# Filling the q and k stacks and the shift rows from SBUF buffers instead of through DRAM, with loads and some events in new blocks

**Profile.** One profiled execution on the slowest core, in us unless ns is written; L12 is line 12 of the kernel. 1 busy time (PEld: TensorE's weight loads), 2 busy tenths in 40 slices (PEclk: granted clock), 3 DMA queues, 4 the chain that ended last, 5 costly groups with the idle time before them and its releaser, 6 DMA issues.

```text
span 1467.1 us, 16794 instructions
## 1 busy us (share of the span) xinstructions
PE 1356.3 (92%) x5600; PEld 521.5 (36%) x5600; DVE 909.6 (62%) x1062; ACT 918.5 (63%) x1298; POOL 166.6 (11%) x124
## 2 busy tenths in 40 slices
PE   3899799999989999999999999999999999989965
PEld 1333233433334343333334333333433333333332
DVE  4765565666656666766666666666666666666332
ACT  2266477575656757666676756667575666757742
POOL 5102011110101101010111101011010101000000
PEclk8799899999999999999999999999999999999986
DMA  8544546464563645445464644647454464722120
GB/s 212 146 111 136 111 138 142 121 132 125 141 120 128 154 134 127 130 137 123 142 153 124 134 119 133 128 133 155 128 129 128 132 129 118 151 86 78 50 82 15
DMA packets 111382, 183.83 MB, mean 125 GB/s; under 512 B 19488, under 2 KB 24624, under 8 KB 111168
## 3 DMA queue, kind: packets, MB, share of 16 engines
q1 hardware_dynamic: 82880, 131.36, 37.7%
q10 hardware_dynamic: 28416, 51.39, 11.9%
HBM read 121.84 MB, written 60.85 MB: 125 GB/s over the span
## 4 chain that ended last, share of the span: by engine, by line
PE 78%; DMA 11%; ACT 5%; DVE 3%; issue 2%; SPq 1%; POOL 0%; ACTq 0%; DVEq 0%; POOLq 0%
PE att L566 30%; PE spare L452 10%; PE ring L539 10%; PE spare L473 9%; PE ring L553 9%; DMA shift<-neg_max 6%; PE spare L479 5%; PE ring L490 2%; DMA q_stack<-shift 2%; PE spare L515 2%; ACT probs L615 1%; DVE row_max L906 1%; ACT probs L732 1%; DMA inv_dram<-dens 1%; SPq L302 1%
## 5 line engine op out<-in xcount | busy, mean ns | idle before, releaser
L906 DVE TENSOR_REDUCE row_max<-ring 128x2 f32<-128x1024 f32 x512 | 611.4, 1221 | 302.5 <-PE ring L553 298.7
L615 ACT ACTIVATE probs<-ring 128x1024 f32<-128x1024 f32 x512 | 505.9, 1022 | 141.2 <-PE ring L539 140.6
L566 PE MATMUL att<-probs,values 128*33 128x512 f32 x2048 | 514.8, 613 | 0.4
L539 PE MATMUL ring<-q_stack,k_stack 51*128 51x512 f32 x1024 | 229.9, 447 | 44.2 <-DMA q_stack<-shift 38.6
L553 PE MATMUL ring<-k_stack,q_stack 49*128 49x512 f32 x1024 | 231.8, 450 | 19.0 <-DMA q_stack<-parts_q 11.3
L566 PEld LDWEIGHTS att<-probs,values 128*33 128x33 f32 x2048 | 92.8, 110 | 233.4 <-issue 226.7
L539 PEld LDWEIGHTS ring<-q_stack,k_stack 51*128 51x128 f32 x1024 | 97.6, 187 | 171.1 <-DVE row_max L906 79.1
L553 PEld LDWEIGHTS ring<-k_stack,q_stack 49*128 49x128 f32 x1024 | 99.3, 190 | 126.7 <-issue 84.4
L479 PE MATMUL spare<-probs2T,values 128*128 128x512 f32 x256 | 127.7, 624 | 4.0 <-issue 2.3
L806 POOL TENSOR_TENSOR split_k<-split_k 128x512 fp32r<-128x512 f32 x32 | 40.7, 1273 | 659.4 <-ACT split_k L700 659.4
L691 ACT ACTIVATE raw<-att 128x512 f32<-128x512 f32 x128 | 77.5, 605 | 9.7 <-PE att L566 9.5
(11 more groups left out here) (78 smaller groups left out, 988.8 us busy)
## 6 DMA issues: line engine op xcount, KB each, us to landing
k_stack<-parts_k SPq DMA_DIRECT2D x192, 128.0 KB, 5.6
q_stack<-parts_q SPq DMA_DIRECT2D x192, 128.0 KB, 5.0
moments_dram<-raw SPq DMA_DIRECT2D x256, 66.0 KB
xs<-x_dram ACTq DMA_DIRECT2D x32, 512.0 KB, 4.9
parts_k<-split_k SPq DMA_DIRECT2D x32, 512.0 KB, 3.2
parts_q<-split_q SPq DMA_DIRECT2D x32, 512.0 KB, 4.4
ctx_v<-ctx_dram ACTq DMA_DIRECT2D x32, 512.0 KB, 4.2
ctx_k<-ctx_dram ACTq DMA_DIRECT2D x16, 512.0 KB, 3.6
```

Of the source, the lines that this page charges most:

```text
L539: last = nc.tensor.matmul(ps[:, a, :], k_stack[p][rows, h, kb * P:kb * P + P], q_stack[p][rows, h, :], start=True, stop=True)
L566: last = nc.tensor.matmul(att[STRIP * a:STRIP * a + COLS, :], values[p][:, kb, HALF * a + h, :], probs[h % 2][:, kb, a, :], start=(kb == 0 ...
L615: nc.scalar.activation(probs[h % 2][:, kb, :, :], slot("st", b, t), ACT.Exp, scale=SCALE).then_inc(exp_done.sem, 1)
L906: nc.vector.reduce_max(row_max[:, t // 16, :, t % 16], slot("mx", d, t), axis=AX.X).then_inc(max_done.sem, 2)
```

**Timings so far.**

- time, median of 3 (lowest to highest): 1478.04 us (1477.36 to 1483.51)
- the profiled execution: time, span: 1468.88 us, 1467.1 us
- TensorE matmul busy: 1356.3 us, 92%
- ScalarE busy: 918.5 us, 63%
- VectorE busy: 909.6 us, 62%
- GpSimd busy: 166.6 us, 11%
- mean granted TensorE clock: 0.955
- HBM read, written: 121.84 MB, 60.85 MB

**Computes.**

```python
# layer 0: cross attention of 16 heads (head size 16) over the context, per batch element
q = einsum('oc,bct->bot', Wq, x) + bq;  k = einsum('oc,bct->bot', Wk, kv) + bk
v = einsum('oc,bct->bot', Wv, kv) + bv
q, v: (b, h, t, d);  k: (b, h, d, t)
attn = softmax(where(kv_mask, einsum('bhqd,bhdk->bhqk', q / sqrt(16), k), -inf))
mean = einsum('bhqk,bhkd->bhqd', attn, v)
ex2 = einsum('bhqk,bhkd->bhqd', attn, v * v)
std = sqrt(relu(ex2 - mean * mean))
xn = masked_instance_norm(x, mask)              # over time, per channel
x = (xn * std + mean) * mask
# layer 1: single-head cross attention (size 32) of x over the same context, plus x
q = einsum('bcn,dc->bnd', x, Wq1) + bq1;  k, v likewise from the context
out = einsum('bcm,bnm->bcn', v, softmax(einsum('bnd,bdm->bnm', q, k))) + x
```

**Modification.** The DRAM buffers of the parts and of the maxima go, with the stores into them. Each stack load now reads the split buffer in SBUF directly, and each half of the shift rows is loaded by four transfers (two strips, two parts) out of neg_max. To make the rows fit, the output channels of the q and k projections are permuted in groups of 64 on the host (`spread`), so that a partition holds a channel of (d, head) instead of (head, d). The split buffers are rewritten only after the stack loads of the element before have landed, neg_max only after the shift loads. LEAD goes from 21 to 23, and loads, gathers and some statistics events move by one to three blocks.

```diff
--- before.py
+++ after.py
@@ -31,23 +31,26 @@
 assert len(UNITS) == BLOCKS and sum(UNITS) == STEPS
 
 
-LEAD = 21
+LEAD = 23
 
 AT = {
-    ("k", 0): -42, ("k", 1): -30, ("q", 0): -27, ("q", 1): -25, ("shift", 0): -4, ("shift", 1): 8, ("v", 0): -7,
+    ("k", 0): -39, ("k", 1): -30, ("q", 0): -27, ("q", 1): -25, ("shift", 0): -4, ("shift", 1): 8, ("v", 0): -7,
     ("v", 1): -6, ("k2", 0): 25, ("v2", 0): 33, ("v2", 1): 34, ("q2", 0): 40, ("s2", 0): 42, ("s2", 1): 43,
     ("s2", 2): 44, ("s2", 3): 45, ("t2", 0): 48, ("t2", 1): 50, ("o2", 0): 50, ("o2", 1): 53, "load q": -29,
-    "load k": -48, "load v": -10, "load x": 21, "load mask": 23, "load ctx 1": 16, "mask": 24, "x sums 0": 25,
-    "x sums 1": 28, "mean^2": 32, "sqrt": 36, "scale 0": 47, "result": 56, "v^2": -7, "mask x 0": 23,
-    "mask x 1": 24, "invert": 25, "stats": 29, "mean": 31, "ex2": 33, "var": 34, "x scale": 37, "x shift": 37,
-    "x mask": 39, "scale 1": 46, "store k": -30, "store q": -22, "store shift 0": -4, "store shift 1": 8,
-    "load shift 0": -2, "load shift 1": 10, "gather dens": 22, "gather mean": 26, "gather ex2": 24,
-    "store inv": 26, "load inv": 29,
+    "load k": -49, "load v": -10, "load x": 20, "load mask": 20, "load ctx 1": 16, "mask": 24, "x sums 0": 25,
+    "x sums 1": 28, "mean^2": 33, "sqrt": 36, "scale 0": 47, "result": 56, "v^2": -5, "mask x 0": 23,
+    "mask x 1": 24, "invert": 25, "stats": 29, "mean": 32, "ex2": 33, "var": 34, "x scale": 37, "x shift": 38,
+    "x mask": 39, "scale 1": 46, "load shift 0": -4, "load shift 1": 8, "gather dens": 23, "gather mean": 25,
+    "gather ex2": 24, "store inv": 25, "load inv": 29,
 }
 
-STACK_LOADS = {0: {-28: 1, -26: 1, -24: 2, -21: 2, -20: 3, -19: 3},
-               1: {-19: 1, -18: 1, -17: 1, -16: 2, -15: 1, -13: 1, -12: 2, -10: 1, -9: 1, -7: 1}}
+STACK_LOADS = {0: {-30: 2, -29: 1, -27: 1, -26: 1, -25: 1, -24: 2, -23: 2, -22: 1, -20: 1},
+               1: {-22: 2, -21: 1, -20: 3, -16: 1, -15: 1, -14: 1, -12: 1, -10: 1, -9: 1}}
 assert all(sum(_by.values()) == 4 * len(Q_PARTS) for _by in STACK_LOADS.values())
+
+assert all(AT[_e] >= AT["gather dens"] for _e in ("gather mean", "gather ex2"))
+
+assert all(AT[f"{_e} 0"] <= AT[f"{_e} 1"] for _e in ("mask x", "x sums"))
 BIG = {AT["t2", _n] % BLOCKS: ("t2", -(AT["t2", _n] // BLOCKS), _n) for _n in range(2)}
 
 SHIFTS = {AT["shift", _n] % BLOCKS: ("shift", -(AT["shift", _n] // BLOCKS), _n) for _n in range(2)}
@@ -130,10 +133,6 @@
     ALU, ACT, AX = mybir.AluOpType, mybir.ActivationFunctionType, mybir.AxisListType
 
 
-    parts_dram = [[nc.dram_tensor(f"parts_{n}{p}", (PARTS, C, T), fp32, kind="Internal").ap()
-                   for p in range(2)] for n in "qk"]
-    shift_dram = [[nc.dram_tensor(f"shift_{h}{p}", (PARTS, HALF * KB, P), fp32, kind="Internal").ap()
-                   for p in range(2)] for h in range(2)]
     moments_dram = [nc.dram_tensor(f"moments_dram{p}", (HEADS, COLS, T), fp32, kind="Internal").ap() for p in range(2)]
     inv_dram = nc.dram_tensor("inv_dram", (HEADS, T), fp32, kind="Internal").ap()
     maskrow_dram = nc.dram_tensor("maskrow", (B, T), fp32, kind="Internal").ap()
@@ -212,11 +211,9 @@
         xq_in, xr_in = Tally("xq_in", 16), Tally("xr_in", 16)
         ctxk_in, ctxv_in, ctx1_in = Tally("ctxk_in", 16), Tally("ctxv_in", 16), Tally("ctx1_in", 16)
         mask_in_ = Tally("mask_in_", 16)
-        parts_out = [Tally(f"parts_out_{n}", 32) for n in "qk"]
-        stack_in = [Tally(f"stack_in{h}", 16 * 4 * len(Q_PARTS)) for h in range(2)]
+        stack_in = [[Tally(f"stack_in_{n}{h}", 16 * 2 * len(Q_PARTS)) for h in range(2)] for n in "qk"]
         maskrow_in = [Tally(f"maskrow_in{h}", 32) for h in range(2)]
-        shift_out = [Tally(f"shift_out{h}", 16) for h in range(2)]
-        shift_in = [Tally(f"shift_in{h}", 32) for h in range(2)]
+        shift_in = [Tally(f"shift_in{h}", 32 * PARTS) for h in range(2)]
         moments_out = [Tally(f"moments_out{n}", 16 * HALF) for n in range(2)]
         mean_in, ex2_in, den_in = Tally("mean_in", 16 * 2), Tally("ex2_in", 16 * 2), Tally("den_in", 16)
         inv_out, inv_in = Tally("inv_out", 16), Tally("inv_in", 16 * CH)
@@ -283,9 +280,7 @@
                         sp.sem_inc(turns, 1)
                     sp.wait_ge(*made["st"].after(d - 2, 16 * half + 16))
                     sp.sem_inc(turns, 1)
-                    sp.wait_ge(*stack_in[half].after(d, 0))
-                    sp.sem_inc(turns, 1)
-                    sp.wait_ge(*parts_out[1].after(d, 32))
+                    sp.wait_ge(*stack_in[1][half].after(d, 0))
                 here = slice(half * HALF // 2, half * HALF // 2 + HALF // 2)
                 if first == 6:
                     sp.wait_ge(*maskrow_in[half].after(d, 0))
@@ -296,34 +291,25 @@
                 for load in range(first, first + count):
                     n, a, j = 1 - load // 6, load // 3 % 2, load % 3
                     if load == 6:
-                        sp.wait_ge(*parts_out[0].after(d, 32))
+                        sp.wait_ge(*stack_in[0][half].after(d, 0))
+                        sp.sem_inc(turns, 1)
                     stack, part = (q_stack, k_stack)[n][p], (Q_PARTS, K_PARTS)[n][j]
-                    row, ch = STRIP * a + D * j, P * a + P // 2 * half
+                    sp.wait_ge(*(rest_made if part else part1)[n].after(d, a + 1))
+                    row, ch = STRIP * a + D * j, P // 2 * half
                     sp.dma_start(stack[row:row + D, here, :].bitcast(fp32),
-                                 parts_dram[n][p][part, ch:ch + P // 2, :].rearrange("(h d) t -> d h t", d=D))\
-                        .then_inc(stack_in[half].sem, 16)
-
-            def store_shift(d, p, half):
+                                 splits[n][ch:ch + P // 2, a, part, :].bitcast(fp32)).then_inc(stack_in[n][half].sem, 16)
+
+            def load_shift(d, p, half):
                 sp.wait_ge(*neg2.after(d, half + 1))
-                sp.sem_inc(turns, 1)
-                sp.wait_ge(*shift_out[half].after(d, 0))
-                sp.dma_start(shift_dram[half][p].rearrange("s r i -> r s i"), neg_max[:, :, :].bitcast(fp32))\
-                    .then_inc(shift_out[half].sem, 16)
-
-            def load_shift(d, p, half):
-                sp.wait_ge(*shift_out[half].after(d, 16))
                 sp.sem_inc(turns, 1)
                 sp.wait_ge(*shift_in[half].after(d, 0))
                 for a in range(2):
-                    src = shift_dram[half][p][:, 16 * a:16 * a + 16, :]
-                    sp.dma_start(q_stack[p][STRIP * a + ROW_MAX:STRIP * a + ROWS, 4 * half:4 * half + 4, :].bitcast(fp32),
-                                 src.rearrange("s (h q) i -> s h (q i)", q=KB)).then_inc(shift_in[half].sem, 16)
-
-            def store_parts(n, d, p):
-                for half in range(2):
-                    sp.wait_ge(*rest_made[n].after(d, half + 1))
-                    sp.dma_start(parts_dram[n][p][:, half * P:half * P + P, :].rearrange("s p t -> p s t"),
-                                 splits[n][:, half, :, :].bitcast(fp32)).then_inc(parts_out[n].sem, 16)
+                    for s in range(PARTS):
+                        row = STRIP * a + ROW_MAX + s
+                        sp.dma_start(q_stack[p][row:row + 1, 4 * half:4 * half + 4, :].bitcast(fp32)
+                                     ,
+                                     neg_max[16 * a:16 * a + 16, s, :].bitcast(fp32))\
+                            .then_inc(shift_in[half].sem, 16)
 
             def store_moments(d, p, j):
 
@@ -383,11 +369,6 @@
                         d = due(b, m, when)
                         if d is not None:
                             load_shift(d, parity(p, when), half)
-                    for half in range(2):
-                        when = AT[f"store shift {half}"]
-                        d = due(b, m, when)
-                        if d is not None:
-                            store_shift(d, parity(p, when), half)
                     d = due(b, m, AT["load inv"])
                     if d is not None:
                         spread_inverses(d)
@@ -410,14 +391,6 @@
                     d = due(b, m, when)
                     if d is not None:
                         gather(d, parity(p, when), ex2, 1, ex2_in)
-                    when = AT["store q"]
-                    d = due(b, m, when)
-                    if d is not None:
-                        store_parts(0, d, parity(p, when))
-                    when = AT["store k"]
-                    d = due(b, m, when)
-                    if d is not None:
-                        store_parts(1, d, parity(p, when))
                     for half in range(2):
                         loaded = 0
                         for when, count in STACK_LOADS[half].items():
@@ -531,9 +504,9 @@
                 h, kb = divmod(t, KB)
                 ps = claim(b, "st", 0, t)
                 if t == 0:
-                    pe.wait_ge(*shift_in[0].after(b, 32))
```

(20 more changed lines are left out.)

**Effect.** The edit saved 3.9% of the run time.

The kernel after takes 1420.99 us (median of 4, 1416.44 to 1426.95), against 1477.7 us (median of 4) before: a ratio of 0.9614, 95% interval 0.9565 to 0.9663. That is 56.7 us faster, where 41 were forecast. The profiled executions lie nearer: 1468.88 us before, 1423.32 us after; the traces can account for that difference only.

The account below looks back on a forecast made before the run. TensorE was taken to bound the kernel, busy 1356 of 1467 us. 34 us of the shift wait plus 8 at the start, less 1 for LEAD 23, made 41 from 1478: 1437 us, between 1422 and 1456.

Parts of the forecast that it names:

- Its one large wait is the first scores matmul of a batch element: Steady state: TensorE's one large wait, at an element's first scores matmul for the shift rows, 38.6 us in 15 waits.
- The change takes the store hop out: Shift rows' chain: the store to DRAM, 5.78 us, goes; four issues and one landing end between 768 and 772.5.
- so nearly all of the wait goes: Steady state: with TensorE ready at 771.8, about 34 of the 38.6 us wait for the shift rows goes.
- DMA bandwidth that nothing waits for: Beyond the start's chain, the removed stores were said only to free DMA bandwidth nobody needs; no gain was counted.
- 34 of 38.6 us: Steady state: the gain counted for TensorE's wait for the shift rows, about 34 of its 38.6 us.
- I count 8 us: Start: two copies to DRAM, 3.03 and 6.33 us, vanish from the chain; k's loads stay ahead of q's; 8 us gained.
- The moved events change no work that TensorE does.: Steady state: loads, gathers and statistics events in new blocks leave TensorE's work the same; no time was counted.
- The rival: ScalarE stalls on the split buffers.: Split buffers held for stack loads: 3 us stalls on 16 elements, k and q; TensorE loses up to 96; slower 0.04.

**Why the prediction was wrong in size and only partly right in cause.**

**The main cause.** The change takes 57 us off (1477.7 to 1421.0 us) because two waits for small transfers go, TensorE's for the row maxima of an element's second half (38.6 to 2.1 us) and VectorE's for the inverse denominators of an earlier element (54.6 us to none), and because the half clock that followed TensorE's waits goes with them (26.8 us of TensorE's busy time). In the kernel before, both small transfers come while an element's bulk transfers still fill the queue. The stores of the q and k parts belong to this bulk, and the bulk begins late: SyncE waits 39.0 us (2.4 us an element) for the stores of the moments, at the gather of the denominators, and the bulk stands behind that wait in program order. VectorE's and SyncE's waits in the kernel before, and one element's transfers in order (start us, us, what; the gather, the first bulk store, the loads of the inverses, VectorE's mean, the load of the shift rows):

```profile
DVE mean L926 <- DMA inv_den<-inv_dram: 54.6, 14, 5.2
SPq L347 <- DMA moments_dram<-raw: 39.0, 16, 3.2
```

```profile
740.22 0.59 SPq L349 DMA_DIRECT2D dens<-moments_dram  x1
740.85 1.10 SPq L325 DMA_DIRECT2D parts_q<-split_q  x2
...
760.96 1.22 SPq L375 DMA_DIRECT2D inv_den<-inv_dram  x2
...
770.59 1.29 DVE L926 TENSOR_TENSOR mean<-mean,inv_den 128x512 f32<-128x512 f32 x2 [3.18 <-DMA inv_den<-inv_dram]
771.10 0.54 SPq L319 DMA_DIRECT2D q_stack<-shift  x2
```

The change does two things against this, and either alone takes nearly all of both waits away. With only the stacks loaded from SBUF, and so without their stores, 6.1 and 6.0 us of the two were left; the store of a second half's maxima then landed in 1.6 us in the median, 6.3 before. With only events moved (the gather one block on, behind the first bulk transfers; VectorE's mean one block later; others), LEAD left at 21 and every copy in DRAM kept, 4.0 us and none were left, and the kernel took 1419.0 us. So the SBUF path is not needed for the gain. The stacks from SBUF alone did not gain (1497.0 us), for a reason of their own: the gather's wait now holds up the loads that free the k buffer, so that ScalarE waited 100.2 us and TensorE 53.6 us behind it; with the gather moved one block on as well, that kernel took 1417.0 us. With everything through DRAM, neither the gather nor VectorE's mean was moved alone, so which of the moved events is sufficient there is argued from the timelines and not shown; moving the store of the inverses alone was not (1482.2 us).

**Point by point.**

1. *"Its one large wait is the first scores matmul of a batch element", for the shift rows.* The wait was the right one, the place was wrong. In before, the load of the inverses (block 7) is issued at 760.96 us and the maxima are written at 764.85 us, so this is block 8, the second half of the shift rows, awaited by the element's seventeenth scores. Had I placed it so, the inverses' loads in the same queue and VectorE's mean in block 9 would have been in view.
2. *"The change takes the store hop out", "so nearly all of the wait goes".* The wait went (38.6 to 2.1 us), but the hop was not what the time hung on. Taking out the hop alone gave 1444.7 us, since VectorE then stood 49.8 us for the inverses and TensorE 28.4 us for VectorE. Putting the hop back into the changed kernel gave 1426.0 us, its wait 5.0 us. This is the failed step in the cause: one chain was followed, and the second, which ended within a few us of it, was not. The prediction also held that the removed stores free "DMA bandwidth that nothing waits for". Two small transfers waited for it: with the stacks from SBUF alone, the wait for the shift rows fell from 38.6 to 6.1 us and that for the inverses from 54.6 to 6.0 us.
3. *"34 of 38.6 us", as the price of the wait.* The missing term is the clock, and it is the step of the sum that failed. TensorE's busy time between the first and the last maxima fell by 26.8 us with the same work, beside 24.1 us of idle time, since half clock came with a wait in 12 places between 200 and 1300 us and is found nowhere there now. In these 12 places 27.3 us were lost, so that such a wait cost its own length and 1.7 or 3.4 us more. The Trainium skill, in "TensorE: Matmul & The Clock Gate", Part 1, says that the array's clock is either 2.4 or 1.2 GHz and falls to the lower one by idleness; the rows agree, with 0.51 in the stretch behind 1.65 us of idle time.
4. *"I count 8 us", at the start.* Nothing came: TensorE begins the maxima at 34.4 us, 34.6 before, and the first maxima are negated 3.8 us later than before. The copies left the chain, but the loads of both stacks fill the same time: the last q load of the first half takes 9.49 us to land, 6.60 before. TensorE's granted clock over the first 60 us was 0.72, against 0.80.
5. *"The moved events change no work that TensorE does."* True of the work, and the wrong question: they change what SyncE issues in which order and when VectorE asks for it, and alone, with LEAD left at 21, they give the whole gain (1419.0 us).
6. *The rival: ScalarE stalls on the split buffers.* It is real; as a rival it was priced too high, and the sum had nothing for it. ScalarE waits 57 us for stack loads, 20.4 of them at the start; TensorE loses about 13 us more than before, not 96. With the k projection three blocks later the kernel took 1405.3 us against 1421.0. So the sum by the traces is 36.5 us of the wait, 26.8 of clock, less 13.1 for this stall and 5.1 at the start and the end: 45.1 of the 45.8 us between the two spans. That the forecast's 41 us lie near this is luck: the clock was left out, the 8 us at the start did not come, and the stall, at nothing in the sum, cost 13. The rest, up to the 56.7 us of the medians, lies in executions that were not profiled.

**The parts do not add.** The stacks alone are slower than before (1497.0 us), the moves with LEAD 23 too (1553.7, since the maxima's matmuls of LEAD 23 wait 87.5 us for stacks that still come through DRAM), and together they take 1426.0, with the shift rows still through DRAM. Each takes away nearly all of both waits of before and brings one of its own, which the other takes away: early stack loads make LEAD 23 possible, and the moved gather lets the split buffers go in time.

The Trainium skill, in "DMA: Bandwidth & Descriptors", "Queues, rings and completion order", says that SyncE's transfers share one row of rings on the 16 DMA engines, and that each engine takes its descriptors in ring order. The trace agrees: the small store of a second half's shift rows took 6.3 us in the median behind the loads of the inverses and of the stacks, and 2.5 us in the changed kernel with that store put back, where the stack stores were gone.

Not settled: the unprofiled executions of before are up to 15 us longer than the profiled one (1468.88), and no trace shows where. The granted clock goes with it: of 13 later executions of this kernel the shortest, 1463.1 us, had a mean of 0.957 and the longest, 1481.1 us, one of 0.946.

**What to carry to other kernels.**

When a wait is to go, look for the next one that ends within a few us of it: taking out one hop of a transfer gave 33 us, and moving events, with every copy left in DRAM, gave the whole gain. In a queue issued in program order, a wait placed ahead of bulk transfers delays all of them (here by 2.4 us an element), and with them every small transfer that comes after; put the wait behind them, or move the small one's consumer. Price an idle gap of TensorE with the slow clock behind it, which in this kernel was worth 26.8 us beside 36.5 us of the gaps themselves.

**What the runs showed of the hardware that was not expected.**

- A stack load from SBUF took SyncE longer to issue than one of the same size from DRAM: 0.59 us against 0.43 us in the median, for 128 KB. The four loads of the shift rows took 0.59 us each, where the prediction counted 0.3.
- Dropping the copies took bytes out of the start, but hardly any busy time of the DMA engines: the first 60 us moved 182 GB/s at a DMA share of 0.74 before, and 128 GB/s at 0.72 after.
